# Four graph layers on one core: the last layer's rounds reordered, and part of its edge products made in an earlier stage

## What was changed

In `s3`, each group's destinations are now multiplied by their own weights (`bd["wd"]`) and its attributes by theirs (`attw`, now for both halves in one product), into `PS[1]`; ScalarE copies the sum to `XD`, and SyncE stores it to `own_d` in DRAM. For this the turned rows share one PSUM bank, `PS[0]`. In the last layer `raw` is one product per half: `ENDS` takes the stored sums in place of the destinations, with an identity in the lower half of `bd["ends"]`. The order within a round changes on ScalarE, TensorE and VectorE. The new tiles are cleared and filled with the other weights; this is partly left out here.

```diff
+        own_d = dram("own_d", (NPAIR * P, HALF))
...
-                        nc.vector.tensor_copy(bd["ends"][q, c], PS[1][0:D, (128, 64)[h]:(192, 128)[h]]).then_inc(b, 1)
+                        nc.vector.tensor_copy(bd["ends"][q, c], i64 if h else PS[1][0:D, 128:192]).then_inc(b, 1)
+                    nc.vector.tensor_copy(bd["wd"][q, q], PS[1][0:D, 64:128]).then_inc(b, 1)
...
-                nc.vector.tensor_copy(attw[:], PS[1][0:4, 256:384]).then_inc(b, 1)
...
+                    nc.vector.tensor_copy(attw[32 * h:32 * h + 4, q], PS[1][0:4, 256:320]).then_inc(b, 1)
...
+        AT = [big[4 + j][0:36, 0:512] for j in range(4)]
+
+        def own_rows(i):
+            return own_d.rearrange("(a f) c -> f a c", f=P)[:, bass.ds(i, 1), :].rearrange("f a c -> f (a c)")
+
+        def spread(name, make_z=False, products=False):
+            TURNED = [PS[0], PS[0] if products else PS[1]]
+            APART = 1 if products else 2
...
+                    if products:
+                        for t in AT:
+                            nc.gpsimd.memset(t, 0.0).then_inc(sem(name + " attributes cleared"), 1)
...
+                    def attributes(i, j):
+                        down = i * -1 + (NPAIR - 1)
+                        for h in range(2):
+                            sp.dma_start(AT[j][32 * h:32 * h + 4, :], comp_d[:, bass.ds(down * PAIR + h * HALF, HALF)]).then_inc(sem(f"{name} attributes landed {j}"), 16)
+
+                    def store(i):
+                        down = i * -1 + (NPAIR - 1)
+                        sp.wait_ge(sem(name + " product kept"), i + 1)
+                        sp.sem_inc(sem(name + " sp turn"), 1)
+                        sp.dma_start(own_rows(down), XD[:, bass.ds(down * 512, 512)]).then_inc(sem(name + " product written"), 16)
...
+                        if products and began(i - 2):
+                            store(i - 2)
+                            if exists(i + 2):
+                                sp.sem_inc(sem(name + " sp turn"), 1)
+                                attributes(i + 2, (j + 2) % 4)
...
+                        store(NPAIR - 2)
+                        store(NPAIR - 1)
+                        sp.wait_ge(sem(name + " product written"), 16 * NPAIR)
...
+                    def keep_product(i):
+                        down = i * -1 + (NPAIR - 1)
+                        act.wait_ge(sem(name + " product"), i + 1)
+                        nc.scalar.activation(XD[:, bass.ds(down * 512, 512)], PS[1][:], ACT.Copy).then_inc(sem(name + " product kept"), 1)
...
+                        if products and began(i - 2):
+                            keep_product(i - 2)
...
                     def turn(i, n, k):
                         pe.wait_ge(sem(f"{name} copied {k}"), 16 * n + 16)
-                        if not (isinstance(i, int) and i < 2):
-                            pe.wait_ge(sem(name + " y"), i - 1)
+                        if not (isinstance(i, int) and i < APART):
+                            pe.wait_ge(sem(name + " y"), i + 1 - APART)
                         for j in range(4):
-                            ins = nc.tensor.transpose(PS[k][:, j * P:(j + 1) * P], Y[k][:, 2 * j:2 * j + 2, :].rearrange("p a d -> p (a d)"), ident[:])
+                            ins = nc.tensor.transpose(TURNED[k][:, j * P:(j + 1) * P], Y[k][:, 2 * j:2 * j + 2, :].rearrange("p a d -> p (a d)"), ident[:])
                         ins.then_inc(sem(name + " turned"), 1)
...
+                    def product(i, m, j):
+                        down = i * -1 + (NPAIR - 1)
+                        pe.wait_ge(sem(name + " kept"), i + 1)
+                        if not (isinstance(i, int) and i == 0):
+                            pe.wait_ge(sem(name + " product kept"), i)
+                        nc.tensor.matmul(PS[1][:], bd["wd"][:], HH[:, bass.ds(down * 512, 512)], start=True, stop=False)
+                        pe.wait_ge(sem(f"{name} attributes landed {j}"), 32 * m + 32)
+                        nc.tensor.matmul(PS[1][:], attw[:], AT[j], start=False, stop=True).then_inc(sem(name + " product"), 1)
...
+                        if products and began(i - 1):
+                            product(i - 1, m if j else m - 1, (j + 3) % 4)
...
-        spread("s3")
+        spread("s3", products=True)
...
                 def load_ends(i):
                     for h in range(2):
-                        sp.dma_start(AT[h], comp_d[:, bass.ds(i * PAIR + h * HALF, HALF)]).then_inc(sem("l3 attr landed"), 16)
-                        sp.dma_start(ENDS[h][D:P, :], HH[h * D:(h + 1) * D, bass.ds(i * 512, 512)]).then_inc(sem("l3 hd landed"), 16)
+                        sp.dma_start(ENDS[h][D:P, :], own_rows(i)[h * D:(h + 1) * D, :]).then_inc(sem("l3 own product landed"), 16)
...
-                    if exists(i + 1):
-                        mean_squared(i + 1, 1 - k)
+                    nc.scalar.preload_act_table_set("sigmoid_and_others")
                     act.wait_ge(sem("l3 total"), i + 1)
                     nc.scalar.activation(OT, PS[3][:], ACT.Identity, bias=col(C_POST)).then_inc(sem("l3 out"), 1)
-                    if exists(i + 1):
-                        std(i + 1, 1 - k)
-                    nc.scalar.preload_act_table_set("sigmoid_and_others")
                     act.wait_ge(sem("l3 gate r"), i + 1)
                     nc.scalar.activation(ZR[:, 512:1024], PS[5][:], ACT.Sigmoid, bias=col(C_R)).then_inc(sem("l3 sr"), 1)
                     act.wait_ge(sem("l3 gate z"), i + 1)
...
                     act.wait_ge(sem("l3 n sum"), i + 1)
                     nc.scalar.activation(NT, RH[:], ACT.Tanh, bias=col(C_IN)).then_inc(sem("l3 n"), 1)
                     load_log_exp(act)
+                    if exists(i + 1):
+                        mean_squared(i + 1, 1 - k)
+                    if exists(i + 4):
+                        ln_square(act, k, "l3", i + 4)
+                    if exists(i + 1):
+                        std(i + 1, 1 - k)
+                    if exists(i + 4):
+                        ln_rstd(act, k, "l3", i + 4)
                     targets(i, r, k)
-                    if exists(i + 4):
-                        normalise(i + 4, k)
...
                 def raw(i):
-                    pe.wait_ge(sem("l3 attr landed"), 32 * i + 32)
                     if not (isinstance(i, int) and i == 0):
                         pe.wait_ge(sem("l3 t"), 2 * i)
-                    for h in range(2):
-                        nc.tensor.matmul(PS[1 + h][:], attw[:], AT[h], start=True, stop=False)
-                    pe.wait_ge(sem("l3 hd landed"), 32 * i + 32)
+                    pe.wait_ge(sem("l3 own product landed"), 32 * i + 32)
                     for h in range(2):
                         pe.wait_ge(sem("l3 hs"), 2 * i + h + 1)
-                        nc.tensor.matmul(PS[1 + h][:], bd["ends"][:], ENDS[h], start=False, stop=True).then_inc(sem("l3 raw"), 1)
+                        nc.tensor.matmul(PS[1 + h][:], bd["ends"][:], ENDS[h], start=True, stop=True).then_inc(sem("l3 raw"), 1)
...
-                    pe.wait_ge(sem("l3 std"), i + 1)
+                    pe.wait_ge(sem("l3 maxima"), i + 1)
+                    nc.tensor.matmul(PS[3][:], bd["u0"][:], own(i), start=True, stop=False)
+                    for h, c in enumerate(both):
+                        nc.tensor.matmul(PS[3][:], bd[("xxA", "xxB")[h]][:], S2[k][:, c], start=False, stop=False)
                     if began(i - 1):
                         pe.wait_ge(sem("l3 n sum"), i)
                     for h, c in enumerate(both):
-                        nc.tensor.matmul(PS[6 + h][:], bd["mq"][:], MM[k][:, c], start=True, stop=False)
-                        nc.tensor.matmul(PS[6 + h][:], bd["xq"][:], S2[k][:, c], start=False, stop=True).then_inc(sem("l3 q"), 1)
-                    nc.tensor.matmul(PS[3][:], bd["u0"][:], own(i), start=True, stop=False)
+                        nc.tensor.matmul(PS[6 + h][:], bd["xq"][:], S2[k][:, c], start=True, stop=False)
+                    pe.wait_ge(sem("l3 std"), i + 1)
                     for h, c in enumerate(both):
-                        nc.tensor.matmul(PS[3][:], bd[("mmA", "mmB")[h]][:], MM[k][:, c], start=False, stop=False)
-                        ins = nc.tensor.matmul(PS[3][:], bd[("xxA", "xxB")[h]][:], S2[k][:, c], start=False, stop=False)
+                        nc.tensor.matmul(PS[6 + h][:], bd["mq"][:], MM[k][:, c], start=False, stop=True).then_inc(sem("l3 q"), 1)
+                    for h, c in enumerate(both):
+                        ins = nc.tensor.matmul(PS[3][:], bd[("mmA", "mmB")[h]][:], MM[k][:, c], start=False, stop=False)
                     ins.then_inc(sem("l3 aggregates used"), 1)
...
-                    ln_out(dve, i - 2, "l3", i)
                     if i == 2:
+                        ln_out(dve, 0, "l3", 2)
                         weighted(1)
 
                 def body(i, r, k):
                         sums(i + 1)
```

(48 more changed lines are left out.)

## The program it belongs to

```python
h = jnp.maximum(_layernorm(x, axis=-1), 0.0)
m = x @ W                       # x is h in here
src, dst = (edge_index[0], edge_index[1])
ew = edge_attr[:, 3:4]
ea = edge_attr[:, :3] @ We + be
xi = ew * m[dst]
xj = ew * m[src]
ea = ew * ea
h = jnp.concatenate([xi, xj, ea], axis=-1) @ Wpre + bpre
...
agg = jnp.concatenate([mean, mn, mx, std], axis=-1)   # of h, by destination
...
out = jnp.concatenate([o1, o2, o3], axis=-1)          # agg, with two scalings by degree
out = jnp.concatenate([m, out], axis=-1) @ Wpost + bpost
gi = out @ Wih + bih
gh = x @ Whh + bhh
...
r = jax.nn.sigmoid(ir + hr)
z = jax.nn.sigmoid(iz + hz)
n = jnp.tanh(i_n + r * h_n)
return (1.0 - z) * n + z * x
```

## Where the time went without the edit

| | |
|---|---|
| time, median of 3 runs | 2755.61 us (2753.26 to 2757.49) |
| profiled execution, its own time | 2759.34 us |
| span of its trace | 2757.7 us |
| mean granted TensorE clock | 0.85 of full speed |
| busy: PE, DVE, POOL, ACT | 69%, 72%, 57%, 36% of the span |
| DMA | 242.29 MB, mean 88 GB/s |

### One profiled run, no edit

The page is one execution under the profiler, slowest core; times in us unless marked ns, Lnnn a source line. Parts: engine busy times, 40 slices in busy tenths (PEclk is TensorE's granted clock), DMA queues, the critical chain, the costliest instruction groups (busy, mean ns, idle before and its releaser), DMA issues. The chain is left out here.

```text
span 2757.7 us, 27166 instructions
## 1 busy us (share of the span) xinstructions
PE 1895.1 (69%) x5928; PEld 938.1 (34%) x5928; DVE 1974.4 (72%) x3542; ACT 987.6 (36%) x1677; POOL 1566.5 (57%) x1463
## 2 busy tenths in 40 slices
PE   2459999996666645425563226387777798888885
PEld 1324444443444422212221113144444233333332
DVE  6948777875888845655554758789996677777773
ACT  0000000000211124425452007466665466666663
POOL 3666666774555536657772213266663156578864
PEclk9969999998777767767776558699999799999998
DMA  2124344443222113311111433222232444454451
GB/s 72 26 77 125 118 132 132 121 129 72 48 48 48 44 46 111 114 42 26 25 25 28 132 124 114 76 66 84 83 83 62 124 126 128 129 133 134 134 133 40
DMA packets 154298, 242.29 MB, mean 88 GB/s; under 512 B 45017, under 2 KB 72900, under 8 KB 153381
## 3 DMA queue, kind: packets, MB, share of 16 engines
q1 hardware_dynamic: 111870, 203.58, 24.3%
q0 software_dynamic: 38400, 37.35, 7.6%
q10 hardware_dynamic: 3958, 0.63, 0.1%
HBM read 183.38 MB, written 66.71 MB: 91 GB/s over the span
## 5 line engine op out<-in xcount | busy, mean ns | idle before, releaser
L1148 POOL DMA_INDIRECT G<-ta,ST x400 | 392.2, 981 | 221.0 <-issue 114.5
L1033 PE MATMUL ps<-big,W0S 128*128 128x512 f32 x800 | 354.2, 596 | 7.6 <-DVE big L1073 7.6
L2245 POOL DMA_INDIRECT out_dram<-XG,SCT x200 | 224.3, 1121 | 145.2 <-issue 144.0
L970 POOL DMA_INDIRECT G<-in_x_dram,ST x200 | 198.2, 991 | 88.5 <-issue 64.7
L890 ACT ACTIVATE SQ<-XC 128x512 f32<-128x512 f32 x100 | 62.6, 626 | 516.3 <-DVE XC L885 516.3
L1033 PEld LDWEIGHTS ps<-big,W0S 128*128 128x128 f32 x800 | 149.3, 191 | 178.0 <-issue 170.0
L2238 POOL DMA_INDIRECT XD<-tb,ST x120 | 149.4, 1245 | 97.2 <-ACT ST L1142 62.7
L919 DVE TENSOR_TENSOR_SCAN S<-FL,CR,ps 64x512 f32<-64x512 bf16 x100 | 127.7, 1277 | 91.6 <-PE ps L1056 89.7
L1153 PE MATMUL ps<-ident,H 128*128 128x128 f32 x300 | 59.7, 333 | 187.8 <-DVE H L906 187.8
L72 ACT ACT_TABLE_LOAD x57 | 73.1, 1283 | 319.6 <-PEq L68 315.5
L978 POOL DMA_INDIRECT XG<-in_x_dram,ST x136 | 138.0, 1015 | 77.8 <-issue 46.0
(11 more groups left out here) (454 smaller groups left out, 4986.4 us busy)
## 6 DMA issues: line engine op xcount, KB each, us to landing
ta<-XD SPq DMA_DIRECT2D x50, 256.0 KB
Y<-XD SPq DMA_DIRECT2D x50, 256.0 KB, 2.4
W0S<-ew_d SPq DMA_DIRECT2D x25, 512.0 KB
TY<-rcnt_d SPq DMA_DIRECT2D x25, 512.0 KB
ta<-in_x_dram SPq DMA_DIRECT2D x25, 500.0 KB, 5.6
tb<-in_x_dram SPq DMA_DIRECT2D x25, 500.0 KB, 6.3
G<-in_x_dram SPq DMA_DIRECT2D x50, 224.0 KB
out_dram<-XG SPq DMA_DIRECT2D x50, 224.0 KB
```

Source lines behind the costliest of these rows:

```text
L970: nc.gpsimd.indirect_dma_start(G[k][:, c, :], None, x, bass.IndirectOffsetOnAxis(ap=ST[k][:, 0, c:c + 1], axis=0)).then_inc(sem(f"l0 src l ...
L1033: ins = nc.tensor.matmul(PS[2 + 2 * h + m][:], W0S[:, g, 2 * m:2 * m + 2, :].rearrange("p l o -> p (l o)"), MASKED[h][g], start=(g == 0), ...
L1148: nc.gpsimd.indirect_dma_start(G[k][:, c, :], None, table, bass.IndirectOffsetOnAxis(ap=ST[k][:, 0, c:c + 1], axis=0)).then_inc(sem(f"{nam ...
L2245: nc.gpsimd.indirect_dma_start(out, bass.IndirectOffsetOnAxis(ap=SCT[:, k, c:c + 1], axis=0), ROW[k][:, c, :], None, bounds_check=N - 1, o ...
```

## Timing with the edit

Run time went up by 0.94%.

The kernel after takes 2781.91 us (2781.55 to 2782.93, 4 runs), the kernel before 2755.97 us in the same comparison: ratio 1.0094, 95% interval 1.0079 to 1.0109, so 26 us slower. It lies in the range, 22 us above the forecast.

A forecast was written before the change was run, and what follows sets the result against it. No engine was busy for the whole last-layer round; a loop of waits across VectorE, ScalarE and TensorE set it, and SyncE's nearly full queue the spreading stage. 2755.6 - 18 - 4 + 19 + 7 = 2760 us, range 2726 to 2790.

The forecast's parts named there:

- the stage's part: Second spreading stage: 19 us more over 25 steps and 7 us more at its end and head, 26 us in all.
- the last layer's gain: Last layer: about 18 us less over some 22 rounds and about 4 us less at the start.
- The queue brings the steps to about 5.1 us: Spreading stage: a store and two small loads, 0.3 us each, lengthen SyncE's queue; about 0.75 us more per step, 19 us.
- The end of the stage costs 5 us, its head 2 us: Spreading stage: the last product, its copy and awaited store add about 5 us, the loads at the head about 2.
- The round of the last layer falls from 22.80 to 22.0 us: Last layer: VectorE's work moves into its waits, two products leave each round; 0.8 us less per round, about 18 us.
- 4 us come at the start: Start of the last layer: the attributes' products vanish, saving about 4 us.
- The loop that was added up: Last layer's round: variance, ScalarE's operands and copy, TensorE's transposes, four products, sigmoid, VectorE's chain to next variance; 22.0 us.
- Two products of TensorE's are taken out of each round: Last layer: the new order takes two TensorE products out of each round; no separate size given for the rounds.
- A lower clock would cost more than before: Last layer: TensorE's products now lie on the loop, so a lower clock there would cost more; no size given.

## Looking back

### Why the prediction was right about the spreading stage, and wrong about the last layer's gain

The main cause: in the second spreading stage (25 steps, one for each group of edges) the store and the two loads of attributes that each step now needs fill the queue in which SyncE issues DMAs, and a step takes 4.96 us in place of 4.26. Put into the kernel before by themselves, these issues made it 2782.3 us; left out of the kernel after, with all products kept, the steps fell to 4.19 us and the kernel to 2764.7 us. VectorE, which had waited 0.8 us for what is made of the rows that the step's copy brings, waited 20.9 us. The stage as a whole took 155.6 us for 128.5. The last layer, which was to pay most of that back, gained 2.2 us.

The measured time lies in the range because the range was 64 us wide. The forecast was a loss of 4 us, and the loss was 26 us: the stage's part came out close, and 20 us of the last layer's gain did not come.

Point by point:

- *The queue brings the steps to about 5.1 us, 19 us in all.* Right in the mechanism, and 16.7 us by size, which is in part luck: the copies stood 5.28 to 5.84 us apart, more than forecast, as the gaps between SyncE's pieces were 0.25 to 0.47 us and not all 0.25, but only from the tenth copy on, while the first ten steps took 4.4 us on average, for 4.1 before. It is the issuing, not the store's traffic: with the three pieces put into the kernel before, and a store of 16 KB in place of 256 KB, the steps still took 5.03 us. The Trainium skill's "DMA: Bandwidth & Descriptors" (section "Issuing engines are not separate DMA queues") says that the DMAs of all issuing engines run on the same 16 DMA engines, and that issuing from several engines at once saves only the time that the sequencer takes to start a DMA, usually small beside the DMA itself. For one copy the trace agrees, with 0.55 us of issuing and 2.3 us from the issue to landing; but eight DMAs are issued in a step, and their issuing and the gaps between were the whole 5.56 us from one copy to the next.
- *The end of the stage costs 5 us, its head 2 us.* Right in kind, a little small: 7.7 and 2.7 us. Without stores the end was still 11.45 us in place of 4.66, so most of it is the last products and their copies, which run one after another. TensorE's clock had a part in it: at a granted clock of 0.50 the last group's products took 4.1 us, while some steps earlier they took 2.1 us.
- *The round of the last layer falls from 22.80 to 22.0 us, 18 us in all, and 4 us come at the start.* The first of the two is the step that failed: the rounds gave nothing, with 22.85 us on average, and the layer gave 2.2 us, not 22. The loop that was added up runs from the standard deviation through ScalarE's operands and its copy of the sources to TensorE's transposes. It held at full clock, in six of 21 rounds, in which the transposes started 0.05 to 0.14 us behind the copy and a round took 21.5 us, better than the forecast. In the 15 others TensorE's clock was at its lower level, 1.2 of 2.4 GHz, for some of the products that wait for the deviation and stand ahead of the transposes. They held the transposes up until 1.48 to 2.77 us behind the copy, so they were the loop, and they were not in the sum. The granted clock over these rounds was 0.93, for 0.97 before. The start held about: it took 53.1 us before, 47.1 us with the new order alone, and 43.9 us with the two products of each round out as well, 3.2 us for the 4 forecast.
- *Two products of TensorE's are taken out of each round.* This had no price, and it is why the clock fell. With the new order and these products kept, the kernel took 2741.0 us, 13.6 us less than before, at a clock of 0.99 in the rounds; with the order and without them, 2754.3 us at 0.93. The two products ran ahead of the one that waits for the deviation and cut TensorE's idle time there from 3.3 to 3.6 us to 1.2 to 1.9 us. Filling that idle time in the kernel after with three products whose results are not used brought the clock back to 0.99 and 7.7 us. The Trainium skill's "TensorE: Matmul & The Clock Gate" (section "Loop structure matters more than you think") says that the loop nest decides whether matmuls keep their clock. The trace agrees for these two loops, 0.99 with the two products and 0.93 without them, though without them the same loop also gave rounds at either speed.
- *A lower clock would cost more than before.* Said, but given no term; it was the missing one.
- *The end of the last layer* had no term. The new order begins to write the rows of the last group but one 5.5 us later against the last gate's product, and the layer's last rounds and end took 6.4 us more (90.7 for 84.3 us), which took most of the 9.1 us that its start gained.

So the parts, by the runs: the order alone -13.6 us, taking two products out of the rounds +9 to +13 us, the spreading stage about +27 us. The shared PSUM bank and the products' places in the orders cost the steps nothing that shows. How much of the spreading stage's loss another issuing engine would have saved is open.

### What to carry to other kernels

Moving work to an earlier stage is cheap only where the engine that issues its transfers has room: count the issues and the gaps of a step, not the bytes. Before products are taken off TensorE, look at what they do between two waits: here two products in an idle time paid for themselves by the clock, as without them the last layer was 12.9 us longer. When a loop is added up, add up the way that would become the longest at the lower clock too. And time each half of a change by itself; here one half was a gain of 13.6 us that the sum hid.

### What the runs showed of the hardware that was not expected

- Removing two products from a round made it slower, from 21.5 to 22.8 us on average; where the clock stayed full, rounds took 21.5 us without them too. The clock was not the same in rounds alike: idle times of 3.3 to 3.6 us were followed by four passes in 1.98 us in six rounds and in 2.4 to 3.8 us in 15. The first 17 rounds of the order with these products kept, with 1.2 to 1.9 us of idle time there, were all at full clock.
- A store of 16 KB took SyncE the same 0.39 us to issue as one of 256 KB, and the gaps between its pieces, 0.25 to 0.47 us each, made 1.65 of the 5.56 us from one copy to the next.
- With rounds of 21.5 us GpSimd's 16 indirect DMAs per group, 23.6 us, look like the next limit of the last rounds.
